# A square root as exp of half a logarithm, with new orders and banks, in a macaron block on 8 cores

## The chip, the cores and the metric

The kernel runs on the 8 cores of one Trainium2 chip. The sixteen sequences are split two to a core; the cores run the same program on their own two sequences and don't talk to each other. The metric is the device time in microseconds (us) of the slowest core; lower is better. Profiles are of one execution, on its slowest core.

## What is computed

Two transformer layers (local attention and a gated feed-forward) before and after a recurrence, each added to the input; `_ln` stands for the reference's layer norm:

```python
x = x + 0.5 * _L0_ffn_ref(_ln(x), ...)          # call 0: two layers
x = x + _L0_attn_ref(_ln(x), ...)               # the recurrence
x = x + 0.5 * _L0_ffn_ref(_ln(x), ...)          # call 1: the same two layers

# the recurrence
gate_x = sigmoid(block_diag_linear(x, ig_w, ig_b))
gate_a = sigmoid(block_diag_linear(x, ag_w, ag_b))
log_a = -8.0 * gate_a * softplus(a_param)
a2 = exp(2.0 * log_a)
multiplier = sqrt(clip(1.0 - a2, 1e-07))
normed_x = x * gate_x * multiplier
p_prefix = clip(exclusive_cumprod(exp(log_a)), 1e-07)
h = p_prefix * cumsum(normed_x / p_prefix)

# a layer: 8 heads of 64, windows of 64 tokens that see themselves and the one before
q, k, v = split(shift_token(x) @ wqkv)
q, k = rotary_xpos(l2norm(q) * qs, l2norm(k) * ks)
x = x + local_attention(q, k, v) @ wo
h = layernorm(shift_token(x)) @ w1 + b1
x = x + (a(h) * gelu(g(h))) @ w2 + b2
```

Shapes: x is (16, 512, 128), all in float32.

## The kernel before

**Tiles.** A core's two sequences of 512 tokens are cut in four tiles of 128 tokens. A *unit* is one tile of one sequence in one layer of one call: 32 units, numbered 0 to 31. A *pair* is the same tile of both sequences: 16 pairs, 0 to 15. Units 0 to 15 and pairs 0 to 7 are call 0, the others call 1. Pairs 4 to 7 end call 0, and for each of them the recurrence runs once, for tile 0, 1, 2, 3. The input of call 1 for a tile is ready when the recurrence of that tile is.

**Stages of a unit.** `qk` and `values` (three matmuls each for a float32 product in two halves, L506 to L508), `rope_q` and `rope_k` on DVE (L984), `squares` on ACT (L710), `square_sums` on DVE (L991), `clamp`, `norms`, `refine` for the l2 norm, `rotate_q` and `rotate_k` on POOL (L884), `norm_k` (L903), transposes `turn_q` and `turn_k` on PE (all transposes are L530), `copy_q` and `copy_k` on ACT, `scores` on PE (L556, L557), `row_least` on DVE (mask and row minimum, L1002), `less` on POOL (the subtraction S, L910), transposes `probs_0` and `probs_1`, exponentials `exps` on ACT (L746), `times_v` on PE (L579), `invert` and `spread` on DVE, `turn_o`, `copy_out`.

**Stages of a pair.** `out_proj` (L595), `residual` (Ym, L1030), `mid`, `mid_stats`, `inverse_std` on POOL (it ends with nmr, L920), `mid_norm` on ACT (nb, L759), `norm_T`, `copy_norm` (mT), `hidden` (L615), `gelu` on ACT (L774), `gated` on DVE (L1052), `down` (L631), `result`.

**Stages of the recurrence, for one tile.** `x_after`, `x_stats`, `x_aggr` (DVE), `x_std` (POOL: xrs, L925), `x_norm` (DVE: xn, L1151), `x_T` (PE), `copy_x` (ACT: R_n), `gates` (PE, L664), `gate_tanh` (ACT, L790), `decays` (ACT: R_m, L799), `one_less` (DVE, L1167), `multiplier` (ACT: the root, L804), `weigh` (POOL, L937), `sums_of_gate`, `floor` (DVE), `prefixes` (ACT, L810 and L812), `weigh_2`, `sums` (DVE: scans to R_S, L1145), `state` (DVE: R_h, L1200), `back` (PE: transpose of R_h), `x2`, `y_stats`, `y_aggr` (DVE), `y_std` (POOL: yrs), `y_norm` (DVE: yn), `y0_T` (PE), `copy_y0` (ACT: Y), `hi` (ACT: hT), `lo` (POOL: hT_lo, L877), and then `qk` of the second call.

**The order.** Each engine walks a list of its own that is written out as numbers: `PE_AT`, `ACT_AT`, `DVE_AT`, `POOL_AT`, `SP_AT` give each stage's place for each unit, pair or tile, and `in_order` sorts them. An engine works its list in order and waits on semaphores; it never lets a later step pass one that waits. `BANK` gives the PSUM bank (0 to 7) of each result, and a matmul waits until the bank's last reader is through (`free`).

**Table sets.** ACT holds one set of function tables. `tables(name)` writes a load (L695) into the list when the wanted set isn't the one loaded. The functions in use lie in three sets: exp and log (`LOG_EXP`), gelu and tanh (`GELU_TANH`), and the root (`SQRT`). Copies and squares need no load.

Of the kernel before, what the change touches and what calls it, by code (L numbers as in the profile page):

```python
# [10 lines left out]
ACT = mybir.ActivationFunctionType  # L11
# [24 lines left out]
    UNIT: dict(qk="1 2 11 15 21 28 33 57 79 84 100 112 127 133 151 168 212 218 226 236 248 260 266 282 288 319 322 337 "  # L36
            "341 349 361 372",
         values="4 6 9 12 16 27 30 59 81 85 103 115 130 145 153 165 213 223 225 234 253 256 269 284 300 326 330 340 "
                "347 365 366 375",
         turn_q="3 14 25 29 43 55 66 72 89 98 119 131 136 150 166 190 220 229 246 254 264 278 281 293 313 331 338 "  # L40
                "346 355 368 379 383",
         turn_k="7 18 26 34 48 60 67 87 93 105 117 132 141 158 171 193 224 232 245 257 274 286 294 302 320 332 343 "
                "354 364 374 385 393",
         scores="10 24 31 38 54 64 74 94 95 109 124 135 149 163 174 195 227 235 251 262 276 291 296 306 323 335 345 "
                "357 369 377 389 396",
         probs_0="17 35 37 46 65 71 88 101 107 118 140 143 164 170 187 199 233 240 255 267 283 297 303 312 329 342 "
                 "356 363 382 390 402 404",
         probs_1="20 36 42 49 69 73 90 106 114 121 142 146 169 176 188 202 237 241 258 268 287 298 307 314 333 348 "
                 "359 376 384 392 403 406",
         times_v0="22 39 41 52 75 77 96 110 122 125 147 154 172 179 191 203 238 243 263 272 289 304 309 317 350 352 "  # L50
                  "370 380 394 397 407 409",
         times_v1="23 40 45 53 76 78 97 111 123 126 148 155 173 180 192 204 239 244 265 273 290 305 310 318 351 353 "
                  "371 381 395 398 408 410",
         turn_o="32 44 50 56 80 82 102 113 128 129 156 159 181 183 205 207 247 249 270 277 299 308 316 321 358 360 "
                "386 387 401 405 413 414"),
# [38 lines left out]
    ONCE: dict(round_wq="0",  # L94
         round_wk="4",
         round_wv="5",
         round_next="21",
         half_bias="70",
         exp_of_a="1",
         gain_of_w1="44")}  # L100
# [1171 lines left out]
```

## Time and profile before

| | us |
|---|---|
| median of 3 runs | 372.97 |
| lowest and highest | 372.39 to 373.15 |
| the profiled execution, its own time | 371.33 |
| its span from first to last instruction, slowest core | 369.5 |
| span of the 8 cores | 368.8 to 369.5 |
| busy: PE, DVE, ACT, POOL | 335.8, 317.0, 268.5, 264.4 |
| ACT table loads | 36, 46.2 in all |

The profiled execution has a time of its own, which is more than its span by what lies before the first and after the last instruction, and it was somewhat faster than the median. In a list of instructions in order of time, each row gives the start from the span's beginning, the duration (of several merged instructions where there is an x2 or more), the engine, the line, the operation, what it writes and reads, and in brackets how long the engine had been idle before it and what it waited for. Instructions of one engine overlap a little.

### The profile page before, as it was taken

What the parts mean: (1) busy time and instruction counts of PE and PEld (TensorE: products, weight loads), DVE (VectorE), ACT (ScalarE), POOL (GpSimd) and SP (SyncE); (2) the same over time, 40 slices, a digit from 0 to 9 for tenths busy, and PEclk for the clock granted to TensorE, in tenths of its full rate; (3) what the DMA queues carried; (4) which work ended last, traced back from release to release, by engine and by line L of the source; (5) the groups of instructions that cost most, each with busy time, mean ns of one, the idle gap of its engine ahead of it and who ended that gap; (6) DMA issues with size and microseconds to landing.
All of it is one profiled execution on the core that took longest, in us unless ns stands there. A gap on an engine that the chain in (4) does not pass through costs nothing.

```text
span 369.5 us, 9919 instructions; the slowest of 8 cores (368.8 to 369.5 us)
## 1 busy us (share of the span) xinstructions
PE 335.8 (91%) x3544; PEld 274.4 (74%) x3544; DVE 317.0 (86%) x1059; ACT 268.5 (73%) x553; POOL 264.4 (72%) x414
## 2 busy tenths in 40 slices
PE   0678999999999999998888778999999999999996
PEld 0457778888888888786665556788888788888874
DVE  3989799978888977988989999998978899987554
ACT  3477586978876877688889985797856996793651
POOL 4689999957977875835347886889766798886220
PEclk9989999999999999999998999999999999999999
DMA  6953100002001101000010210200010211110001
GB/s 158 311 158 85 31 19 3 14 4 58 17 17 31 30 16 32 17 2 1 2 29 0 62 31 0 60 17 11 6 33 2 56 32 32 33 28 3 17 0 43
DMA packets 8865, 13.84 MB, mean 37 GB/s; under 512 B 1264, under 2 KB 3952, under 8 KB 8816
## 3 DMA queue, kind: packets, MB, share of 16 engines
q1 hardware_dynamic: 8816, 13.21, 14.2%
q8 instruction: 28, 0.46, 0.5%
q14 instruction: 21, 0.17, 0.2%
HBM read 5.23 MB, written 0.52 MB: 16 GB/s over the span
## 4 chain that ended last, share of the span: by engine, by line
PE 62%; DVE 14%; POOL 12%; ACT 5%; issue 5%; DMA 1%; SPq 0%; DVEq 0%; POOLq 0%; ACTq 0%
PE banks L530 16%; PE banks L615 11%; PE banks L579 7%; PE banks L595 6%; PE banks L556 5%; PE banks L631 5%; PE banks L506 4%; POOL rot L884 4%; PE banks L508 3%; PE banks L507 3%; POOL S L910 2%; DVE S L1002 2%; DVE ss L991 1%; ACT L695 1%; DMA small<-in_small 1%
## 5 line engine op out<-in xcount | busy, mean ns | idle before, releaser
L884 POOL TENSOR_TENSOR rot<-rot,rsin 128x512 f32<-128x512 f32 x64 | 82.2, 1290 | 6.1 <-DVE rsin L984 6.1
L1002 DVE CUSTOM_DVE_ANT_0 S<-banks,cst,rn 128x128 f32<-128x128 f32 x256 | 72.6, 345 | 9.3 <-PE banks L557 8.7
L910 POOL TENSOR_TENSOR S<-S,mn 128x512 f32<-128x512 f32 x64 | 66.7, 1047 | 15.0 <-DVE mn L1002 14.7
L746 ACT ACTIVATE PT<-banks 128x512 f32<-128x512 f32 x64 | 37.4, 598 | 16.5 <-PE banks L530 16.2
L506 PE MATMUL banks<-wqkv_hi,hT 128*128 128x512 f32 x96 | 45.0, 469 | 4.3 <-POOL hT_lo L877 3.2
L710 ACT ACTIVATE sq<-banks 128x512 f32<-128x512 f32 x64 | 36.4, 598 | 17.2 <-PE banks L508 10.4
L695 ACT ACT_TABLE_LOAD x36 | 46.2, 1283 | 3.5 <-POOL Va L872 2.9
L984 DVE TENSOR_TENSOR rot<-banks,rope 128x512 f32<-128x512 f32 x64 | 43.6, 681 | 4.2 <-ACT sq L710 3.8
L615 PE MATMUL banks<-mT,w 128*128 128x256 f32 (+1 forms) x192 | 44.6, 382 | 0.7 <-ACT mT L689 0.7
L984 DVE TENSOR_TENSOR rsin<-banks,rope 128x512 f32<-128x512 f32 x64 | 43.5, 680 | 0.0
L530 PE MATMUL banks<-cst,rot 128*128 128x128 f32 x256 | 39.3, 281 | 3.2 <-POOL rot L884 1.8
L530 PE MATMUL banks<-cst,S 128*128 128x128 f32 x256 | 38.2, 276 | 4.0 <-POOL S L910 2.6
L508 PE MATMUL banks<-wqkv_lo,hT 128*128 128x512 f32 x96 | 39.3, 409 | 0.0
L507 PE MATMUL banks<-wqkv_hi,hT_lo 128*128 128x512 f32 x96 | 39.0, 406 | 0.0
L615 PEld LDWEIGHTS banks<-mT,w 128*128 128x128 f32 (+1 forms) x192 | 33.0, 178 | 7.9 <-ACT mT L689 1.2
L991 DVE TENSOR_REDUCE ss<-sq 128x16 f32<-128x1024 f32 x32 | 38.6, 1207 | 0.0
L579 PEld LDWEIGHTS banks<-Va,PT 128*64 128x64 f32 x512 | 32.2, 137 | 8.2 <-issue 6.2
L579 PE MATMUL banks<-Va,PT 128*64 128x65 f32 x512 | 36.4, 224 | 1.7 <-DVE rsin L984 0.8
L530 PEld LDWEIGHTS banks<-cst,rot 128*128 128x128 f32 x256 | 30.0, 144 | 9.4 <-POOL rot L884 2.7
L579 PE MATMUL banks<-Vb,PT 128*64 128x65 f32 x512 | 36.5, 224 | 0.0
L530 PEld LDWEIGHTS banks<-cst,S 128*128 128x128 f32 x256 | 29.1, 140 | 9.5 <-POOL S L910 4.4
L556 PE MATMUL banks<-KT,QT 64*64 64x128 f32 x512 | 35.1, 276 | 0.2 <-DVE rsin L984 0.2
(127 smaller groups left out, 812.1 us busy)
## 6 DMA issues: line engine op xcount, KB each, us to landing
Va<-Vb SPq DMA_DIRECT2D x56, 130.0 KB, 2.3
w_in<-in_wqkv SPq DMA_DIRECT2D x3, 256.0 KB, 5.7
w_in<-in_wqkv SPq DMA_DIRECT2D x1, 768.0 KB, 9.0
w<-in_w SPq DMA_DIRECT2D x2, 341.0 KB, 8.1
xs<-in_x SPq DMA_DIRECT2D x4, 128.0 KB, 7.3
wo<-in_wo SPq DMA_DIRECT2D x1, 512.0 KB, 7.0
rope<-in_consts SPq DMA_DIRECT2D x1, 512.0 KB, 8.7
out<-xs SPq DMA_DIRECT2D x4, 128.0 KB, 1.8
```

What stands on the lines that cost most here:

```text
L506: pe.matmul(o, hi, wqkv_hi[:, u.layer, cols], start=True, stop=False)
L507: pe.matmul(o, lo, wqkv_hi[:, u.layer, cols], start=False, stop=False)
L508: return pe.matmul(o, hi, wqkv_lo[:, u.layer, cols], start=False, stop=True)
L530: m = pe.transpose(banks[bank][:, P * c:P * (c + 1)], chunk, ident)
L556: pe.matmul(o[0:64], q[:, 0:64], ka, start=True, stop=True)
L579: m = pe.matmul(banks[bank][keys, (DH + 1) * h:(DH + 1) * (h + 1)], PT[:, u.par, half, h, keys], v[:, u.seq, u.tile, 4 * half + h, :], sta ...
L615: m = pe.matmul(banks[bank][0:rows, WIDE * n:WIDE * (n + 1)], w1[:, p.layer, HID * n + first:HID * n + first + rows], mT[:, p.par, :], sta ...
L695: act.preload_act_table_set(name)
L884: pool.tensor_tensor(c4[:, heads], c4[:, heads], s4[:, heads, 1::-1, :], ALU.add).then_inc(po_add, 1)
L910: pool.tensor_tensor(s4, s4, least, ALU.subtract).then_inc(po_S, 1)
L984: m = dve.tensor_tensor(buf[:, u.par, 512 * n:512 * (n + 1)].rearrange("p (h d) -> p h d", d=DH), q3, table, ALU.mult)
L1002: m = dve.tensor_tensor_reduce(S[:, u.par, half, h % 4, :], banks[bank_of("scores", u.n, e)][:, P * j:P * (j + 1)], mask, rn[:, u.n % 4, h ...
```

## The change

`multiplier` no longer uses the square root. It computes a logarithm of the same argument, waits for it with a new semaphore `ac_lm`, and takes the exponential of half of it, both from the set that holds exp and log. The set `SQRT` is gone. The numbers in `PE_AT`, `ACT_AT`, `DVE_AT`, `POOL_AT` and the digits in `BANK` are all new (`SP_AT` isn't); of these tables a few lines stand for all.

```diff
-LOG_EXP, GELU_TANH, SQRT = "natural_log_exp_and_others", "gelu_and_others", "sqrt_and_others"
+LOG_EXP, GELU_TANH = "natural_log_exp_and_others", "gelu_and_others"
...
             def multiplier(p):
-                tables(SQRT)
+                tables(LOG_EXP)
                 act_once.wait_ge(dv_m, p.ended + 1)
-                act.activation(R_m[:], R_m[:], ACT.Sqrt, scale=-0.25).then_inc(ac_m, 1)
+                act.activation(R_m[:], R_m[:], ACT.Ln, scale=-0.25).then_inc(ac_lm, 1)
+                act_once.wait_ge(ac_lm, p.ended + 1)
+                act.activation(R_m[:], R_m[:], ACT.Exp, scale=0.5).then_inc(ac_m, 1)
...
-         multiplier="163 177 194 205",
-         prefixes="160 176 190 212"),
+         multiplier="166 174 191 209",
+         prefixes="160 177 193 215"),
...
-    BETWEEN: dict(x_T="177 196 211 228",
-         gates="182 198 214 230",
-         back="201 216 231 250"),
+    BETWEEN: dict(x_T="177 196 210 226",
+         gates="182 198 213 228",
+         back="199 214 229 252"),
```

In the changed file lines 804 and 806 are the logarithm and the exponential, and every line after them is two further down than before.

On ACT, in the recurrence of tile 0: the decay (R_m from R_gate), the prefixes (R_rec, R_pc), two exponentials (PT), the table load and the root before:

```order
L799 ACTIVATE R_m<-R_gate,decay 128x256
L810 ACTIVATE R_rec<-R_L 128x256
L812 ACTIVATE R_pc<-R_L 128x256
L746 ACTIVATE PT<-banks23 128x512
L746 ACTIVATE PT<-banks45 128x512
L695 ACT_TABLE_LOAD
L804 ACTIVATE R_m<-R_m 128x256
L689 ACTIVATE QT<-banks67 128x4x128
L759 ACTIVATE nb<-banks01,nmr,rs 128x128 x2
L689 ACTIVATE KT<-banks01 128x4x128
```

and after:

```order
L799 ACTIVATE R_m<-R_gate,decay 128x256
L812 ACTIVATE R_rec<-R_L 128x256
L814 ACTIVATE R_pc<-R_L 128x256
L746 ACTIVATE PT<-banks01 128x512
L746 ACTIVATE PT<-banks67 128x512
L689 ACTIVATE KT<-banks01 128x4x128
L689 ACTIVATE QT<-banks67 128x4x128
L759 ACTIVATE nb<-banks01,nmr,rs 128x128 x2
L804 ACTIVATE R_m<-R_m 128x256
L806 ACTIVATE R_m<-R_m 128x256
```

The load is gone, the copies of K and Q and the normalisation nb stand ahead of the multiplier, and the multiplier is two instructions. In tile 1 the multiplier moved the other way, from behind two copies to OT and the prefixes to a place ahead of them.

On PE, in the recurrence of tile 1, after the scores of unit 15: the gates' product, the transposes of S for unit 15 (banks<-cst,S), the down projection of pair 6 (gT,w2) and the transpose of R_h, before:

```order
L664 MATMUL banks67<-R_n,gate_w 128x256 x2
L530 MATMUL banks23<-cst,S 128x128 x4
L631 MATMUL banks23<-gT,w2 128x256 x3
L530 MATMUL banks67<-cst,R_h 128x128 x2
L530 MATMUL banks67<-cst,S 128x128 x4
```

after:

```order
L664 MATMUL banks67<-R_n,gate_w 128x256 x2
L530 MATMUL banks23<-cst,R_h 128x128 x2
L530 MATMUL banks23<-cst,S 128x128 x4
L631 MATMUL banks45<-gT,w2 128x256 x3
L530 MATMUL banks67<-cst,S 128x128 x4
```

The transpose of R_h moved ahead of the first transpose of S and of the down projection. A little further on PE, at the hand-over of tile 0 to call 1, before:

```order
L530 MATMUL banks23<-cst,w_in 128x128 x2
L530 MATMUL banks67<-cst,O 128x128 x4
L595 MATMUL banks45<-OT,wo 128x256 x4
L530 MATMUL banks23<-cst,yn 128x128 x2
L530 MATMUL banks67<-cst,Ym 128x128 x2
L530 MATMUL banks01<-cst,xn 128x128 x2
L506 MATMUL banks67<-wqkv_hi,hT 128x512
```

after:

```order
L530 MATMUL banks45<-cst,w_in 128x128 x2
L530 MATMUL banks23<-cst,O 128x128 x4
L530 MATMUL banks67<-cst,yn 128x128 x2
L595 MATMUL banks45<-OT,wo 128x256 x4
L530 MATMUL banks23<-cst,xn 128x128 x2
L530 MATMUL banks01<-cst,Ym 128x128 x2
L506 MATMUL banks45<-wqkv_hi,hT 128x512
```

The transpose of yn (`y0_T`) moved ahead of the output projection of pair 7.

On POOL, around the inverse deviation xrs of tile 0, before:

```order
L920 TENSOR_TENSOR nmr<-nm,rs 128x2
L923 TENSOR_SCALAR xmv<-xmv 128x2
L925 TENSOR_TENSOR xrs<-xmv,half_neg 128x2
L910 TENSOR_TENSOR S<-S,mn 128x512
L884 TENSOR_TENSOR rot<-rot,rsin 128x512 x2
L910 TENSOR_TENSOR S<-S,mn 128x512 x2
```

after:

```order
L922 TENSOR_TENSOR nmr<-nm,rs 128x2
L912 TENSOR_TENSOR S<-S,mn 128x512
L925 TENSOR_SCALAR xmv<-xmv 128x2
L927 TENSOR_TENSOR xrs<-xmv,half_neg 128x2
L912 TENSOR_TENSOR S<-S,mn 128x512 x2
L886 TENSOR_TENSOR rot<-rot,rsin 128x512
```

The subtraction of unit 13 moved ahead of xrs, and those of unit 14 ahead of the rotations of unit 15.

## Rows read from the trace of the kernel before

**Rows 1.** Busy time by stretch: start:end, length, busy us by engine, clock, DMA

```profile
core 1: us, PE busy (x) PEld busy (x) DVE busy (x) ACT busy (x) POOL busy (x), PEclk, DMA share, GB/s
0.00:50.00 50.00, 34.32 (x277) 26.08 (x278) 39.83 (x129) 28.86 (x63) 40.09 (x64) 0.97 0.51 140
50.00:150.00 100.00, 99.71 (x1156) 84.69 (x1155) 87.47 (x303) 76.72 (x161) 79.04 (x123) 1.00 0.09 21
150.00:186.00 36.00, 31.61 (x335) 25.33 (x333) 32.17 (x113) 29.04 (x57) 18.43 (x32) 1.00 0.03 6
186.00:236.00 50.00, 41.01 (x360) 30.89 (x364) 48.93 (x141) 40.44 (x80) 35.70 (x55) 0.97 0.15 33
236.00:355.00 119.00, 118.84 (x1381) 100.05 (x1374) 101.61 (x360) 89.06 (x187) 89.84 (x140) 1.00 0.09 21
355.00:369.50 14.50, 10.35 (x49) 7.42 (x48) 6.96 (x19) 4.34 (x11) 1.31 (x4) 1.00 0.09 27
```

**Rows 2.** Groups of ACT, 150 to 236 us: busy us, mean ns, idle before

```profile
L695 ACT ACT_TABLE_LOAD x14 | 18.0, 1283 | 0.2
...
L799 ACT ACTIVATE R_m<-R_gate,decay 128x256 f32<-128x256 f32 x4 | 2.4, 595 | 0.0
L804 ACT ACTIVATE R_m<-R_m 128x256 f32<-128x256 f32 x4 | 1.7, 417 | 0.0
```

**Rows 3.** ACT in order of time, tiles 0 and 1: start, us, instruction

```profile
167.40 1.28 ACT L695 ACT_TABLE_LOAD   x1
168.69 0.42 ACT L804 ACTIVATE R_m<-R_m 128x256 f32<-128x256 f32 x1
...
169.49 0.80 ACT L759 ACTIVATE nb<-banks,nmr,rs 128x128 f32<-128x128 f32 x2
...
182.75 1.28 ACT L695 ACT_TABLE_LOAD   x1
...
184.43 0.77 ACT L689 ACTIVATE Y<-banks 64x256 f32<-64x256 f32 x2
```

**Rows 4.** PE in order of time, 156 to 187 us

```profile
156.11 0.44 PE L530 MATMUL banks<-cst,xn 128*128 128x128 f32 x2 [0.66 <-DVE xn L1151]
...
175.84 0.63 PE L530 MATMUL banks<-cst,S 128*128 128x128 f32 x4
...
182.18 1.99 PE L595 MATMUL banks<-OT,wo 128*128 128x256 f32 x8 [0.69 <-ACT OT L689]
184.01 0.38 PE L530 MATMUL banks<-cst,yn 128*128 128x128 f32 x2
...
185.40 0.38 PE L530 MATMUL banks<-cst,xn 128*128 128x128 f32 x2
186.50 0.50 PE L506 MATMUL banks<-wqkv_hi,hT 128*128 128x512 f32 x1 [0.72 <-POOL hT_lo L877]
```

**Rows 5.** DVE in order of time, tiles 0 and 1

```profile
153.78 2.28 DVE L1151 TENSOR_SCALAR xn<-xs,xmv,xrs 128x128 f32<-128x128 f32 x2 [0.21 <-POOL xrs L925]
...
170.49 1.00 DVE L1151 TENSOR_SCALAR xn<-xs,xmv,xrs 128x128 f32<-128x128 f32 x2 [1.15 <-POOL xrs L925]
...
176.79 0.41 DVE L1200 TENSOR_TENSOR R_h<-R_pc,R_S 128x256 f32<-128x256 f32 x1
```

**Rows 6.** POOL in order of time, behind xrs of tile 0 and at nmr

```profile
153.71 1.04 POOL L910 TENSOR_TENSOR S<-S,mn 128x512 f32<-128x512 f32 x1
154.71 2.50 POOL L884 TENSOR_TENSOR rot<-rot,rsin 128x512 f32<-128x512 f32 x2
...
169.15 0.20 POOL L920 TENSOR_TENSOR nmr<-nm,rs 128x2 f32<-128x2 f32 x1
```

**Rows 7.** Writers of xn and of R_S: ns min/median/max; mean ns of xn

```profile
L1151 DVE TENSOR_SCALAR xn<-xs,xmv,xrs x8: 334/543/1322, 153.8 to 203.0; 128x128 f32<-128x128 f32 x8
...
L1145 DVE TENSOR_TENSOR_SCAN R_S<-R_gx,R_S,zero_col x6: 450/465/1433, 186.4 to 223.5; 128x128 f32<-128x128 f32 x6
...
L1151 DVE TENSOR_SCALAR xn<-xs,xmv,xrs 128x128 f32<-128x128 f32 x8 | 5.5, 724 | 1.5 <-POOL xrs L925 1.5
```

More of the change, by code:

```diff
@@ L35 @@
 PE_AT = {
[L36 to L55, printed above, removed]
@@ L121 @@
+    PAIR: dict(lo="2 12 24 32 62 78 93 113 141 149 168 180 195 213 233 243",
+         inverse_std="51 58 74 96 111 123 133 142 179 197 217 228 252 270 274 275"),
+    BETWEEN: dict(x_std="125 134 140 151",
+         weigh="135 139 152 167"),
+    NORMS: dict(y_std="0 4 7 11 138 145 161 177"),
     ONCE: dict(rest_wq="1",
@@ L123 @@
          rope_rest="15",
[L124 removed]
+         rope_1="36")}
 DVE_AT = {
[L126 to L139 removed]
@@ new lines @@
+    PAIR: dict(residual="52 61 80 105 122 138 160 193 251 272 297 308 337 355 371 375",
+         mid_stats="54 63 83 108 124 141 161 195 255 275 300 312 339 358 372 377",
+         mid_aggr="57 64 84 109 126 142 162 196 256 276 301 313 340 359 373 378",
+         gated="65 79 94 123 135 156 176 205 269 286 309 320 353 374 379 382",
+         result="68 85 96 128 137 158 180 207 274 290 314 323 357 376 381 384"),
+    BETWEEN: dict(x_stats="143 164 189 212",
+         x_aggr="146 166 190 214",
+         x_norm="148 169 192 218",
+         one_less="167 183 211 232",
+         sums_of_gate="157 179 206 234",
+         floor="159 181 209 236",
+         gated_x="165 187 203 228",
+         weigh_2="172 191 217 241",
+         sums="174 194 219 243",
+         state="175 198 220 245",
+         x2="177 200 224 247"),
@@ L159 @@
+    NORMS: dict(y_stats="0 5 9 15 178 201 227 248",
+         y_aggr="1 7 11 18 182 204 229 252",
+         y_norm="2 12 16 23 188 208 233 254"),
     ONCE: dict(least_a="3",
-         rest_wv="8",
-         rope_0="7",
-         norm_of_w1="26",
+         rest_wv="13",
+         rope_0="6",
+         norm_of_w1="27",
          softplus="4",
-         rest_next="30"),
-    LAST: dict(x_after="139 161 183 210 364 380 383 385")}
+         rest_next="29"),
+    LAST: dict(x_after="139 163 186 210 366 380 383 385")}
@@ L168 @@
     LAST: dict(store="0 0 0 0 32 33 34 35")}
[L170 to L179 removed]
+BANK = dict(qk=("56573671343466055123530663650506", "47024057027507337646754734102624"),
+            values="42437432301741220561116240411442", turn_q="56016735052724267306441235357021",
+            turn_k="55211445665460613540352553171527",
+            scores=("46512243635076666432557301315242", "35243027421327235761076257030464"),
+            probs_0="57621073035707130222356657443155", probs_1="72023672271247773447515121673200",
+            times_v=("02000606224404420266044420606642", "13111717335515531377155531717753"),
+            turn_o="73607116525651031022102725171346", out_proj="3064443557075712", mid="4514310104061072",
+            norm_T="2121620010267237", hidden=("6425700616245001", "3516131030410412", "1250515461366330"),
+            down="6400724323263544", x_T="5121", gates="0722", back="2412", turn_x="04534631", y0_T="02017776",
+            bias_of_w1="3")
 def bank_of(stage, n, j=0):
```

185 lines of the change are left out of this document (85 added, 100 removed).

## The prediction

> **What bounds the kernel now.** I read the busy time by stretches first. TensorE (PE) works 335.85 of 369.5 us, and its idle time lies in three places: 15.68 us before 50 us, 13.38 us between 150 and 236 us (4.39 + 8.99), and 4.15 us after 355 us; in the 219 us between these it idles 0.45 us [rows 1]. Where PE has no gap, another order of the same matmuls gives nothing. The middle is the hand-over from the first feed-forward call over the recurrence to the second call, and all four square roots stand there.
>
> From 186 to 236 us VectorE (DVE) is busy 48.93 of 50 us and ScalarE (ACT) 40.44 [rows 1]. DVE sets the pace there, so what ACT saves in that stretch goes to ACT's waits. Only what starts that stretch earlier, or takes time off DVE in it, reaches the end. Before it, from 150 to 186 us, DVE waits 3.83 us and PE 4.39 us [rows 1]: the chain of a tile through DVE, GpSimd (POOL), PE and ACT sets the pace, and there a table load can be on the path.
>
> **What the change takes from ACT and adds.** ACT executes 14 table loads from 150 to 236 us, 1.283 us each [rows 2]. The changed order has 8 there and 30 instead of 36 in all: four loads of the root's set go, and two of the four reloads behind them (for the other two tiles another load followed the root anyway). Off ACT: 6 x 1.283 = 7.70 us. Added: four Exp of 128x256. The root itself takes 0.417 us on that shape and the Exp of the decay, with a per-partition scale and bias, 0.595 us [rows 2]; the new Exp takes two immediates, so it is nearest to the first. It must wait for the Ln before it, so it can't overlap with it: I take 0.45 us each, 1.8 us, between 1.7 and 2.6. ACT gains 5.9 us net. If all of it were on the path the time would fall by 5.9 us; if none, by nothing. The places decide.
>
> The row behind a load starts 0.01 us after it ends: 167.40 + 1.28, then 168.69 [rows 3]. The Trainium skill's page "ScalarE: Activation LUTs", section "What ACT_TABLE_LOAD costs", adds a drain of about 1380 ns and says 2.66 us a switch, by which six would free 16 us of ACT; the rows have the 1.283 us of that page and not the drain, so the measurement decides.
>
> **Tile 0 of the recurrence.** The load at 167.40 stands between two exponentials and the root, and behind it waits the normalisation of a pair (nb, 169.49) [rows 3]. That one also needs nmr from POOL, which ends at 169.15 + 0.20 = 169.35 [rows 6]. So the load cost it 0.14 us and no more. The copy of K goes ahead of nb in the new order and the scores of unit 15 can start over a microsecond earlier, but DVE stands at xn of the second tile, which waits 1.15 us for POOL [rows 5], and POOL's order ahead of it is unchanged. I take 0.1 us.
>
> **Tile 1.** The load at 182.75 and the root push the copy to Y, which starts at 184.43 [rows 3]. But the transpose of yn (y0_T) that this copy reads runs only at 184.01, behind the eight matmuls of the output projection at 182.18 [rows 4]. Removing the load alone would have given nothing here. The new order puts the transpose ahead of the projection and the root's two steps ahead of two copies to OT, and both blocks go together. From Y on the path is: hT, hT_lo, the query product of the second call at 186.50, for which PE waited 0.72 us [rows 4]. The next thing late is what PE has ahead of it: xn's transpose, which ends at 185.40 + 0.38 = 185.78 [rows 4], so I let the product start 0.7 us earlier, and DVE, whose next work is the rotation tables' product on it, enter its full stretch 0.7 us earlier.
>
> **Tiles 2 and 3.** Four of the six saved loads lie from 199 to 215 us. DVE doesn't wait there [rows 1]: 0 us. What hides the added Exp is that same cover; if it were gone the four would cost at most 1.8 us.
>
> **What the orders move besides.** POOL had a subtraction S and two rotations right behind xrs of tile 0, and xn of that tile ran beside them: 2.28 us for two instructions [rows 5, 6]. The same instruction takes between 0.334 and 1.322 us, median 0.543 [rows 7]. The new order does the subtraction of unit 13 ahead of xrs, and behind xrs come two subtractions for unit 14 whose input DVE only makes after xn, so POOL is still: 2.28 falls to some 0.67 us. Against that, the subtraction ahead (1.04 us) makes xrs later by up to that much: 1.61 - 1.04 = 0.6 us, about the 0.66 us that PE waits for xn at 156.11 [rows 4]. I take 0.6 us.
>
> The Trainium skill's "Advanced Engine Details and Errata" says in "VectorE Performance Modes" that the second port of the Vector engine to SBUF is shared with GpSimd and the two block each other; the spread in rows 7 agrees with that.
>
> In the start the lists are much reordered (qk 2 and 3 ahead of values 2 and 3, rotate_q 0 ahead of y_std 2, y_norm 1 ahead of rope_k 0). POOL is the pacemaker there, with the same work in total; PE's idle time is mostly before 20 us, behind the first loads. I find 1 us gained for the second tile's input and 1 us lost for rope_k 0: 0, between -0.7 and +0.7. After 355 us PE waits 4.15 us of 14.5 [rows 1] in a chain that both orders share: 0. Banks: no wait of PE above comes from one, so 0.
>
> **Sum.** 0.6 + 0.1 + 0.7 = 1.4 us off. The profiled execution has a span of 369.5 us and a time of 371.33 us, so 1.83 us lie around the span: 368.1 of span, 369.9 of its own time. That execution was 1.64 us under the median of 372.97, so in terms of the median 371.6 us.
>
> **Rivals.**
>
> *A, the forecast, 371.6 us, chance 0.42.*
>
> *B, off the path: 372.9 us, chance 0.22.* nmr, xrs and the output projection arrive when they did, and the 0.6 us at the entry is eaten by the later xrs. For it: the first load cost 0.14 us only, DVE is full afterwards. Against it: two waits of PE, 0.66 and 0.72 us, have their cause moved.
>
> *C, slower: 374.4 us, chance 0.20.* The transpose of R_h (back 0) now stands ahead of a transpose of S and of the down projection (probs_0 15, down 6). Before, those two began at 175.84, and R_h came from DVE at 176.79 to 177.20 [rows 4, 5]. If R_h comes no earlier, PE stands 1.4 us with the down projection behind it. The root of tile 0 is also later than before, since it now follows nb: nb's two end at 170.29, and Ln and Exp end near 171.2, where the root ended at 169.11 [rows 3]; weighing on POOL, the sums and R_h hang on it, up to 0.7 us more. Together 2.1 us against the 0.6 + 0.1 gained, so +1.4. Against it: on DVE the product R_h is moved ahead of three gated products (1.2 us), which should bring R_h to about 176.3. It decides from an R_h later than 177.2.
>
> *D, DVE's full stretch shrinks: 369.1 us, chance 0.16.* The eight xn take 0.724 us in the mean where the fastest took 0.334, an excess of 3.1 us, of which tile 0 has 1.6; the slowest scan to R_S took 1.433 us where the median is 0.465, 1.0 us more [rows 7]. Every one of these has another neighbour on POOL now. If the rest of both goes, 1.5 + 1.0 = 2.5 us come on top of A. For it speaks only that tile 0's pairing is dissolved; against it, that nothing in the new lists keeps POOL still beside the later tiles.
>
> **How the numbers follow.** The likeliest is A, 371.6. D lies below 369.3, C above 374; dropping the outer part of each leaves 369.3 to 374.2 for eight in ten. The gain has a floor in DVE's idle time from 150 to 236 us, 3.83 + 1.07 = 4.9 us, without D; C's price has its ceiling in the 2.1 us and the start's 0.7. About 0.2% (0.75 us) is what a measurement of this kernel can tell from no change. Faster by more: A but for its upper edge, D and a little of B, 0.58; within: most of B and the edges of A and C, 0.23; slower: C, 0.19.
>
> **What would show it.** Right: 30 table loads, 8 of them in the middle; xn of tile 0 near 0.7 us with PE's wait ahead of x_T gone; the query product of unit 16 near 185 us (1.4 us earlier than 186.50); DVE as full as before behind it; no new gap of PE in the start. Wrong: a gap of PE ahead of the transpose of R_h near 176 us (C); the product of unit 16 still at 186.5 (B); DVE's busy time in the middle down by 3 us or more, 1.6 of it in tile 0's xn (D); idle time of PE before 50 us off 15.7 by over 0.7.

## The result: 0.87% slower, and the profile after

| | before | after |
|---|---|---|
| median, us | 373.01 | 375.88 |
| lowest to highest | 372.39 to 373.15 | 375.72 to 376.57 |
| runs | 4 | 4 |

The ratio is 1.0087, interval 1.0074 to 1.0101: slower, by 2.9 us between the medians. The forecast was 371.6 us with 374.2 as its upper end, so the time lies outside the range. Comparisons here leave out runs in which one die was disturbed.

**The cores come apart.** Before, the eight spans lay between 368.8 and 369.5 us. The view of the cores of the changed kernel:

```profile
core 0: 371.8 us, clock 0.972
core 1: 370.9 us, clock 0.979
...
core 3: 373.7 us, clock 0.968
...
core 6: 374.1 us, clock 0.972
core 7: 369.5 us, clock 0.980
```

The best core is as good as before; the slowest is 4.6 us behind it, and the metric takes the slowest. So two cores have to be read: 7, which reaches the middle about when it did before, and 6, which comes late to it as well. Busy time by stretch, as in [rows 1], of core 7 and then of core 6:

```profile
core 7: us, PE busy (x) PEld busy (x) DVE busy (x) ACT busy (x) POOL busy (x), PEclk, DMA share, GB/s
0.00:50.00 50.00, 36.68 (x309) 28.91 (x311) 41.93 (x131) 30.54 (x66) 40.55 (x64) 0.93 0.51 138
...
150.00:186.00 36.00, 31.80 (x338) 25.83 (x337) 31.68 (x113) 27.53 (x56) 18.35 (x31) 1.00 0.02 6
186.00:236.00 50.00, 41.46 (x347) 31.76 (x349) 46.78 (x138) 36.34 (x80) 34.56 (x54) 0.93 0.12 29
```

```profile
core 6: us, PE busy (x) PEld busy (x) DVE busy (x) ACT busy (x) POOL busy (x), PEclk, DMA share, GB/s
0.00:50.00 50.00, 33.21 (x259) 26.05 (x260) 38.75 (x119) 26.73 (x59) 37.00 (x62) 0.90 0.46 130
...
186.00:236.00 50.00, 40.90 (x323) 31.18 (x322) 45.11 (x129) 33.96 (x74) 32.94 (x51) 0.90 0.12 28
```

In the middle DVE was busy for 48.93 of 50 us [rows 1]; now for 46.78 and 45.11. The engine that set the pace waits, and it has no less to do: over the whole span it is busy for 315.1 to 317.9 us on the eight cores, before for 316.7 to 318.1. The idle time of PE before 50 us was 15.68 us [rows 1], and is 16.79 on core 6 and 13.32 on core 7; the other seven cores before idled 13.1 to 14.3 us there.

**What did come as forecast.** ACT in the middle has 8 loads in place of 14 [rows 2], and 30 in all; xn of tile 0 takes 0.60 us for two instructions in place of 2.28 [rows 5], with no wait of PE ahead of its transpose. ACT's groups from 150 to 236 us, and DVE and then PE at the entry, core 7:

```profile
L695 ACT ACT_TABLE_LOAD x8 | 10.3, 1283 | 0.1
```

```profile
153.64 0.60 DVE L1153 TENSOR_SCALAR xn<-xs,xmv,xrs 128x128 f32<-128x128 f32 x2
```

```profile
154.47 0.38 PE L530 MATMUL banks<-cst,xn 128*128 128x128 f32 x2
```

**The hand-over, core 7.** PE in order of time, against [rows 4]. The names: yn, xn and Ym are transposes `y0_T` 4, `x_T` 2 and `mid` 7; wqkv is the query and key product of unit 16; R_n is `gates` 2, and from 204 us on xn and R_n are `x_T` 3 and `gates` 3; mT is `hidden` 7.

```profile
181.49 0.44 PE L530 MATMUL banks<-cst,yn 128*128 128x128 f32 x2 [0.95 <-DVE yn L1153]
181.77 1.89 PE L595 MATMUL banks<-OT,wo 128*128 128x256 f32 x8
184.38 0.44 PE L530 MATMUL banks<-cst,xn 128*128 128x128 f32 x2 [0.72 <-DVE xn L1153]
185.15 0.44 PE L530 MATMUL banks<-cst,Ym 128*128 128x128 f32 x2 [0.34 <-DVE Ym L1032]
185.35 0.48 PE L506 MATMUL banks<-wqkv_hi,hT 128*128 128x512 f32 x1
...
186.82 1.02 PE L664 MATMUL banks<-R_n,gate_w 128*128 128x256 f32 x4
188.64 0.44 PE L530 MATMUL banks<-cst,R_h 128*128 128x128 f32 x2 [0.79 <-DVE R_h L1202]
189.54 0.44 PE L530 MATMUL banks<-cst,nb 128*128 128x128 f32 x2 [0.46 <-ACT nb L759]
190.45 4.54 PE L615 MATMUL banks<-mT,w 128*128 128x256 f32 x12 [0.47 <-ACT mT L689]
...
204.17 0.44 PE L530 MATMUL banks<-cst,xn 128*128 128x128 f32 x2 [1.46 <-DVE xn L1153]
...
208.68 2.05 PE L664 MATMUL banks<-R_n,gate_w 128*128 128x256 f32 x4 [3.03 <-DVE rsin L986]
```

Before, on the same core, PE had these rows at the same places:

```profile
184.35 0.44 PE L530 MATMUL banks<-cst,Ym 128*128 128x128 f32 x2 [0.74 <-DVE Ym L1030]
...
185.72 0.50 PE L506 MATMUL banks<-wqkv_hi,hT 128*128 128x512 f32 x1 [0.72 <-POOL hT_lo L877]
...
187.90 1.02 PE L664 MATMUL banks<-R_n,gate_w 128*128 128x256 f32 x4
188.76 0.44 PE L530 MATMUL banks<-cst,nb 128*128 128x128 f32 x2
189.04 0.43 PE L530 MATMUL banks<-cst,R_h 128*128 128x128 f32 x2
189.67 2.88 PE L615 MATMUL banks<-mT,w 128*128 128x256 f32 x12 [0.21 <-ACT mT L689]
...
206.05 1.13 PE L664 MATMUL banks<-R_n,gate_w 128*128 128x256 f32 x4 [0.96 <-ACT R_n L689]
```

Three things are to be seen. The twelve matmuls of `hidden` 7 take 4.54 us where they took 2.88, on six of the eight cores (2.86 on cores 0 and 3): the granted clock is at its half level, 1.2 in place of 2.4 GHz, and ahead of them stand idle times of 0.79, 0.46 and 0.47 us, where before one product followed the other (the values' product of unit 16 stood ahead of the gates; in the new order it comes behind them, with seven steps between). The fourth tile's gates wait 3.03 us for a DVE read (rsin) that has nothing to do with gates: it reads the query product of unit 18, and both were given bank 2. And those gates run at half clock too, 2.05 in place of 1.13 us, on all eight cores.

The two slowest cores, 3 and 6, have a further slow product that core 7 has not: the output projection of pair 7, right behind the wait of 0.95 us for yn. It takes 3.02 and 3.40 us where the six others take 1.89 and all cores before 1.99. PE of core 6:

```profile
185.33 3.40 PE L595 MATMUL banks<-OT,wo 128*128 128x256 f32 x8
```

**The start, cores 6 and 1.** Two windows of each; the clock is the third number from the end:

```profile
core 6: us, PE busy (x) PEld busy (x) DVE busy (x) ACT busy (x) POOL busy (x), PEclk, DMA share, GB/s
16.00:22.00 6.00, 2.49 (x14) 1.68 (x14) 6.00 (x13) 3.15 (x9) 5.27 (x9) 0.98 0.78 265
22.00:28.00 6.00, 5.31 (x43) 3.95 (x42) 4.32 (x18) 3.51 (x10) 5.48 (x9) 0.50 0.51 131
```

```profile
core 1: us, PE busy (x) PEld busy (x) DVE busy (x) ACT busy (x) POOL busy (x), PEclk, DMA share, GB/s
16.00:22.00 6.00, 3.34 (x16) 1.78 (x15) 6.00 (x13) 3.33 (x9) 5.28 (x9) 1.00 0.75 246
22.00:28.00 6.00, 5.04 (x53) 3.85 (x51) 5.71 (x26) 5.25 (x13) 5.48 (x9) 1.00 0.53 141
```

From 16 to 22 us PE stands idle for 3.5 us on core 6 and 2.7 on core 1. Then core 6 is at half clock for all of 22 to 28 us and its DVE idles 1.68 us there; core 1 stays at full clock and its DVE idles 0.29 us. The idle time before does not by itself tell which core is hit: cores 0 and 3, which are at 0.50 and 0.56 between 20 and 30 us, idle 2.6 and 2.5 us from 16 to 22 us, no more than core 1. And half clock is not new there: before, all eight cores are at 0.76 to 0.84 between 20 and 30 us; now four are at 1.00, one at 0.83 and three at 0.50 to 0.66.

A mark that every kernel passes is the transposes of Ym of pair 2. Before, the eight cores start them at 89.5 to 90.3 us. After, five cores at 88.8 to 89.4; the three cores with a clock of 0.50 to 0.66 between 20 and 30 us start them at 91.6, 92.5 and 92.7, 2.4 to 3.5 us behind the mean of the five. The 0.7 us by which the five seem to be ahead of before are the mark's own: in the new list 29 products with wqkv stand ahead of it and before 30, and one such product, three matmuls that start 0.23 us apart, is 0.7 us. At equal work the five are level with before. The Trainium skill says in "TensorE: Matmul & The Clock Gate", Part 1, that the throttled state is the default and activity releases it. The rows agree as far as they go: each product at half clock here, 4.54 us for what takes 2.88, comes after idle times of PE.

### The profile page after: what moved, and what is told of

The parts are those of the page before. It is cut to its first block, busy times and chain, and to the rows that moved or that the text cites. A ratio compares the mean times of both kernels' runs of the same rounds, so it can differ in the third digit from the quotient of the medians.

```text
span 374.1 us, 9908 instructions; the slowest of 8 cores (369.5 to 374.1 us)
## 1 busy us (share of the span) xinstructions
PE 340.0 (91%) x3544; PEld 280.3 (75%) x3544; DVE 316.6 (85%) x1059; ACT 262.1 (70%) x551; POOL 263.7 (70%) x414
## 4 chain that ended last, share of the span: by engine, by line
PE 65%; DVE 13%; POOL 11%; issue 5%; ACT 3%; DMA 2%; SPq 0%; DVEq 0%; POOLq 0%
PE banks L530 17%; PE banks L615 10%; PE banks L579 7%; PE banks L595 7%; PE banks L556 6%; PE banks L631 5%; PE banks L506 4%; PE banks L508 4%; PE banks L507 4%; POOL rot L886 3%; POOL S L912 2%; POOL rot L905 2%; DMA small<-in_small 2%; DVE R_S L1147 1%; DVE S L1004 1%
## 5 line engine op out<-in xcount | busy, mean ns | idle before, releaser
L615 PE MATMUL banks<-mT,w 128*128 128x256 f32 (+1 forms) x192 | 46.5, 394 | 0.9 <-ACT mT L689 0.9
L615 PEld LDWEIGHTS banks<-mT,w 128*128 128x128 f32 (+1 forms) x192 | 34.1, 183 | 8.9 <-ACT mT L689 1.6
L579 PEld LDWEIGHTS banks<-Va,PT 128*64 128x64 f32 x512 | 33.0, 140 | 6.1 <-issue 5.5
L556 PE MATMUL banks<-KT,QT 64*64 64x128 f32 x512 | 36.3, 283 | 1.2 <-ACT KT L689 1.0
L557 PE MATMUL banks<-KT,QT 64*64 64x128 f32 x512 | 36.3, 283 | 0.0
```

The lines of the kernel that those rows point to most:

```text
L556: pe.matmul(o[0:64], q[:, 0:64], ka, start=True, stop=True)
L579: m = pe.matmul(banks[bank][keys, (DH + 1) * h:(DH + 1) * (h + 1)], PT[:, u.par, half, h, keys], v[:, u.seq, u.tile, 4 * half + h, :], sta ...
L615: m = pe.matmul(banks[bank][0:rows, WIDE * n:WIDE * (n + 1)], w1[:, p.layer, HID * n + first:HID * n + first + rows], mT[:, p.par, :], sta ...
```

## The experiments

The kernels are put together from the two lists: the start (to 50 us), the steady part (to 150), the entry of tiles 0 and 1 (to the query product of unit 16 at 186), the middle, and the rest, each with its own banks. Their tables are set in fewer lines, so the matmul helpers have line numbers 39 to 41 lower in them than in the changed kernel. Ratios are to the kernel before, with intervals.

**1 and 2. Formula alone, orders alone.** `f_only` is the kernel before with

```diff
-                tables(SQRT)
+                tables(LOG_EXP)
-                act.activation(R_m[:], R_m[:], ACT.Sqrt, scale=-0.25).then_inc(ac_m, 1)
+                act.activation(R_m[:], R_m[:], ACT.Ln, scale=-0.25).then_inc(ac_lm, 1)
+                act_once.wait_ge(ac_lm, p.ended + 1)
+                act.activation(R_m[:], R_m[:], ACT.Exp, scale=0.5).then_inc(ac_m, 1)
```

and `orders_sqrt` the changed kernel without these lines.

> The kernel before with the root as Exp of half the Ln and nothing else: every order and every bank as before. Theory O (the loss is in the new orders and banks, the formula is harmless): tile 0 and 1 lose a load, but in this order Y of tile 1 still waits for its transpose behind the output projection, so 372.4 to 373.1 us, the same as before within 0.2%. Rival F (the formula itself costs: two dependent passes of ACT ahead of the multiplier on the way to the weighing): 374 us or more, most of the +2.9 us.

> The other half: the new orders and banks of the changed kernel, with Sqrt as before. Theory O: as slow as the changed kernel or slower, 375.9 to 377 us (the loads of the root's table set come back where DVE is not always waited for). Rival F: about 373 us.

Measured: 0.9993 (0.9982 to 1.0004) and 1.0150 (1.0126 to 1.0175). The formula costs nothing and brings next to nothing in the old order; the loss is in the orders and banks. Not expected: in the new orders the formula is worth 0.6% (1.0150 against 1.0087). With the root those lists have 37 table loads, without it 30; that lists laid out without the loads suffer from them would explain it, but it was not tested.

**3 to 5. Which part of the list.** `start_old` takes the start from before, `start_new` takes nothing but the start from the changed kernel.

```diff
 # start_old: lists and banks of
-start: after   steady: after   entry: after   middle: after   rest: after
+start: before  steady: after   entry: after   middle: after   rest: after
```

> The changed kernel with the first 50 us of all four lists (and their banks) as before; from there on everything of the changed kernel. Theory S (the start of the changed kernel has gaps of PE after which the granted clock of some cores falls, and these cores come 3.2 us later into the middle): the slowest core loses that, about 373 us, and the spans of the eight cores lie within 1.5 us of each other instead of 4.6. Theory M (the loss is in the middle, bank wait of 3.03 us and the matmuls at half clock, and the cores' spread comes from there as well): 375.5 us or more, no change.

> The kernel before with the formula and only the first 50 us of the lists and banks of the changed kernel. Theory S: slowest core late by up to 3 us, about 375.5 us, with cores apart by 3 us or more and a granted clock below 0.9 in the first 50 us of the slow ones. Theory M: 372.5 to 373.1 us, the cores together.

Measured: `start_old` 1.0046 (1.0029 to 1.0063), its cores within 1.6 us. So about half of the loss goes with the start, as theory S has it, and half stays: neither theory alone is enough. `start_new` gave 1.0247 (1.0225 to 1.0269) and is no test: at its seam the transposes of O of unit 4 got the bank of the query product next to them, and PE waited 4.07 us at 80 us. `start_free` mends that with one digit.

```diff
-turn_o: unit 4 in bank 0
+turn_o: unit 4 in bank 1
```

> start_new with one bank digit changed: the transposes of O of unit 4 sat in the bank of the query product next to them and TensorE waited 4.07 us at 80 us; now they go to bank 1. Left is the new order of the first 50 us alone. Theory S (the gaps of TensorE in the new start let the granted clock of some cores fall at 20 to 34 us, and the slowest core sets the time): 1.003 to 1.008 of before, the spans of the cores 2 us or more apart. Theory M: within 0.2% of before, the cores together.

Measured: 1.0078 (1.0057 to 1.0098), cores 1.9 us apart in the profiled run. It bears S out in sign, but over a microsecond of it is the seam again (from pair 0 to pair 2 its cores take 32.0 us where before took 31.4 with a product of 0.7 us more in between), so its size isn't used.

**6 and 7. The idle stretch of the start, filled with work of no use.** Both are the changed kernel whole; `values` of unit 0 had waited 1.01 us for bank 4.

```diff
-values: unit 0 in bank 4
+values: unit 0 in bank 3                       # st_bank and st_thrice
+                for _ in range(2 if u.n == 0 else 0):        # st_thrice only
+                    times_wqkv(banks[bank], u, 2)
                 times_wqkv(banks[bank], u, 2).then_inc(pe_v, 1)
```

> The changed kernel whole, with the values' product of unit 0 in a free bank (3 in place of 4, where it waited 1.01 us for a VectorE read) and done three times: 1.4 us of TensorE work of no use in the gap ahead of the third transpose of yn at 21.4 us. Theory S (idle of TensorE between 16 and 21 us lets some cores' clock fall): the half level at 21 to 28 us is gone from all cores or nearly all, the spans come together, and 1.0087 of before falls by 0.4 to 0.8%. Rival (the clock falls by something else than TensorE's gaps there, so that it is chance which core is hit): still 2 or 3 cores in 8 late by over 2 us, 1.007 to 1.010.

> The changed kernel with only the bank of the values' product of unit 0 moved (3 in place of 4). The product starts 1.01 us earlier and the idle time moves from ahead of it to behind it, with the same total. Theory S by the sum of idle time: no change, 1.007 to 1.010, two or three cores late. If it is the wait itself that costs: below 1.006.

Measured: `st_thrice` 1.0042 (1.0028 to 1.0057), `st_bank` 1.0082 (1.0067 to 1.0097) against the changed kernel's 1.0087. In `st_bank` the clock between 20 and 30 us is 0.66 on four of the eight cores; in `st_thrice` it is 0.96 or more on all, and they reach pair 2 at 88.1 to 90.2 us. Core 4 of `st_thrice`:

```profile
core 4: us, PE busy (x) PEld busy (x) DVE busy (x) ACT busy (x) POOL busy (x), PEclk, DMA share, GB/s
16.00:22.00 6.00, 4.32 (x21) 2.99 (x21) 6.00 (x13) 3.23 (x9) 5.29 (x9) 1.00 0.65 230
22.00:28.00 6.00, 5.05 (x52) 3.74 (x50) 5.71 (x26) 5.26 (x13) 5.48 (x9) 1.00 0.46 114
```

Six matmuls whose result nobody needs, with the digit, take 0.45% off the time, and 0.40% against `st_bank`, which has the digit alone. That is the start's share, shown by an edit that changes nothing but what PE does in its idle time: the gap, not a place in the list, is the cause. Moving the gap without filling it does nothing. The other kernels say the same. In the five with the new start and no filler (the changed kernel, `orders_sqrt`, `start_new`, `start_free`, `st_bank`) 14 of 40 cores are at 0.66 or less between 20 and 30 us; in the three with the filler (`st_thrice` and, below, `all_repairs` and `old_middle`) none of 24 is below 0.95. What decides which core is hit stays open.

The spans did not come together as expected: in `st_thrice` they still lie between 368.9 and 371.8 us. Five of its cores have the slow output projection of pair 7, 2.94 to 3.58 us.

**8 to 10. The middle: the bank of the fourth gates, and a first try at the filler.** From here the base is `start_old`, so that the start's scatter is out of the way.

```diff
-gates="0722"
+gates="0723"                                   # so_gates, so_both
-PE: gates 2, back 1, norm_T 7, hidden 7, down 7, qk 17, turn_x 3, y0_T 5, values 16
+PE: gates 2, values 16, back 1, norm_T 7, ...  # so_fill, so_both; values 16 in bank 1
```

> start_old with one digit changed: the gates' product of the fourth tile goes to bank 3 in place of bank 2. In start_old it waits 3.03 us for a VectorE read of the query product of unit 18 in bank 2, and then takes 2.05 us at half clock. Theory G (this wait is one of the two losses of the middle): the product starts about 3 us earlier and takes 1.03 us, the gates' part of ScalarE ceases to wait, and the time falls from 1.0046 of before by 0.5 to 1.5 us, to 1.001 to 1.003. Rival V (VectorE is what is full there and it reads at the same pace): the wait goes and the time stays at 1.0046 within 0.2%.

> start_old with the values' product of unit 16 put back between the gates of the third tile and the transposes of R_h (with three bank digits exchanged so that it has a free bank). In start_old TensorE has gaps of 0.78, 0.45 and 0.47 us there, and hidden.7 behind them takes 4.54 us at half clock. Theory H (the missing filler lets the clock fall, and the 1.7 us of the slow matmuls are then waited for by VectorE): hidden.7 takes 2.9 us again and the time falls by 0.5 to 1.7 us. Rival N (the gaps come from R_h and nb and the clock falls in spite of the filler, or the 1.7 us are hidden): no change beyond 0.2%.

> start_old with both edits, the bank of the fourth gates and the values' product. Theories G and H together: the two add, 1.0046 falls to about 0.998 to 1.000, and if the entry's gain of 1.4 us is then kept, a little below before. Under V and N: 1.0046 as start_old.

Measured: 1.0034 (1.0023 to 1.0045), 1.0083 (1.0068 to 1.0098), 1.0055 (1.0043 to 1.0068). The digit brought 0.12% on `start_old`, within the intervals, and 0.28% between `so_fill` and `so_both`, outside them but for their edges: worth something, far less than the 3.03 us of the wait. The reason is in core 0 of `so_gates`:

```profile
206.96 1.13 PE L623 MATMUL banks<-R_n,gate_w 128*128 128x256 f32 x4
...
212.07 0.50 PE L465 MATMUL banks<-wqkv_hi,hT 128*128 128x512 f32 x1 [2.24 <-DVE mn L963]
```

The gates come early and at full clock, and PE then waits 2.24 us for the next DVE read: theory V for the greater part. (`hidden` 7 takes 4.54 us on this core and on core 5, and 2.86 us on the six others.) `so_fill` missed by my own choice of bank: bank 1 held Ym's transposes until ACT's nb had read them, and PE waited 1.67 us for that at 191 us.

**11 and 12. The filler again, in two ways.** Both on `so_gates`: `so_fill3` puts `values` 16 at the same place in bank 3, which is free there, and ACT's copy of it where it was before the change; `so_twice` moves nothing and does the third tile's gates two times.

```diff
-                for n in (1, 0):
+                for n in (1, 0) * (2 if p.ended == 2 else 1):      # so_twice, in gates
```

> so_gates with the values' product of unit 16 between the gates of the third tile and the transposes of R_h, in bank 3, which is free there (in so_fill it waited 1.67 us for bank 1), and ScalarE's copy of it between nb and mT as before the change. Theory H (the missing filler lets the clock fall): hidden.7 takes 2.9 in place of 4.54 us, and 1.0034 falls by 0.3 to 0.45% to about 1.000. Rival N: hidden.7 still at half clock, or at full clock without the time following: 1.0025 to 1.004.

> so_gates with the four matmuls of the third tile's gates done twice (the same result, 1 us of work with no bank, no wait and no reader of its own), in the gap of 0.79 us ahead of the transposes of R_h. Theory H: 1 us more work on TensorE makes the kernel faster, since hidden.7 behind it stays at full clock, 2.9 in place of 4.54 us: 1.000 to 1.002. Rival N (what the engine did in this gap is not what the clock goes by): hidden.7 at 4.5 us, R_h's transposes 0.2 us later, 1.0034 to 1.004.

Measured: both 1.0015 (1.0003 to 1.0028 and 1.0003 to 1.0027) against 1.0034 of `so_gates`. PE of core 5 of `so_twice`:

```profile
187.38 1.89 PE L623 MATMUL banks<-R_n,gate_w 128*128 128x256 f32 x8
...
191.00 2.86 PE L574 MATMUL banks<-mT,w 128*128 128x256 f32 x12 [0.47 <-ACT mT L648]
...
205.16 0.69 PE L489 MATMUL banks<-cst,xn 128*128 128x128 f32 x2 [3.24 <-DVE xn L1112]
...
207.70 2.08 PE L623 MATMUL banks<-R_n,gate_w 128*128 128x256 f32 x4
```

`hidden` 7 is back at 2.86 us, on all eight cores of both kernels, with two of the three idle times ahead of it still there. Since only two of eight cores of `so_gates` had it slow, the count over all kernels says more: where nothing fills the gap of 0.79 us (the changed kernel, `orders_sqrt`, `start_old`, `so_gates`, `st_thrice`, `st_bank`) it is slow on 30 of 48 cores, and where something that need not wait does (`so_fill3`, `so_twice` and, below, `mid_first`, `qk_first`, `all_repairs`) on none of 40. Filling that one gap is enough. One microsecond more work makes the kernel 0.7 us faster; the intervals overlap at their edges, but two different fillers give the same. Much of the 1.7 us that the matmuls gained is not seen at xn of tile 3: its transpose comes 115.5 us behind Ym of pair 2, in `so_gates` 115.1, PE waits 3.24 us for it in place of 1.45, and the next gates run at half clock. The gain stands at Ym of pair 8, 143.1 us behind pair 2 in the mean of the cores against 143.6. Which of the steps between brings it I did not follow.

**13 and 14. The entry alone.** The kernel before with the formula and the new order of tiles 0 and 1.

```diff
-start: before  steady: before  entry: before  middle: before  rest: before
+start: before  steady: before  entry: after   middle: before  rest: before
+values: unit 16 in bank 1 (entry_new), in bank 6 (entry_free)
```

> The kernel before with the formula, and of the new orders only the stretch of tiles 0 and 1 (150 to 186 us; the scores of unit 13 to the query product of unit 16) with its banks. The forecast's own steps alone: xn of tile 0 at 0.7 us in place of 2.28, y0_T ahead of the output projection, the query product of unit 16 over 1 us earlier. If they hold and are kept, 0.9960 to 0.9975 of before (1.4 us less than the 0.9993 of the formula alone would be 0.9955). Rival B of the forecast (eaten behind 186 us, since VectorE's stretch is not shortened): 0.999 to 1.000.

> entry_new with one bank digit changed. At its end the values' product of unit 16 sat in bank 1, which the mid step's pair held until ScalarE's nb had read it, and TensorE waited 2.54 us there with the gates of the third tile behind it; now it goes to bank 6, free since unit 15. Theory K (bank waits of one digit are what costs; the new order of tiles 0 and 1 is good): 1.0108 of before falls by 2.5 us or more, to 0.995 to 0.999. Rival E (the order of tiles 0 and 1 itself costs): it stays above 1.003.

Measured: `entry_new` 1.0108 (1.0092 to 1.0125), with this wait on core 5, by the view of waits:

```profile
PE banks L465 <- ACT nb L718: 2.6, 1, 2.6
```

One digit again. `entry_free` has only two runs to go by, 373.12 and 373.21 us, beside a kernel before of mostly 371.6 to 373.3: about 1.002, without an interval. The digit was worth some 3 us, as theory K has it; but K's 0.995 to 0.999 isn't there. The new entry alone, without that wait, gives nothing, where the forecast's gain should have shown best. `entry_free`, core 0:

```profile
174.99 0.44 PE L489 MATMUL banks<-cst,R_h 128*128 128x128 f32 x2 [0.99 <-DVE R_h L1161]
180.21 0.66 PE L489 MATMUL banks<-cst,O 128*128 128x128 f32 x4 [0.72 <-DVE O L983]
181.82 0.44 PE L489 MATMUL banks<-cst,yn 128*128 128x128 f32 x2 [0.96 <-DVE yn L1112]
184.71 0.44 PE L489 MATMUL banks<-cst,xn 128*128 128x128 f32 x2 [0.72 <-DVE xn L1112]
185.49 0.44 PE L489 MATMUL banks<-cst,Ym 128*128 128x128 f32 x2 [0.34 <-DVE Ym L991]
```

R_h of tile 0 comes over 2 us earlier than on the same core of `f_only` (174.99 against 177.45), and ten microseconds later Ym of pair 7 comes later (185.49 against 184.97). In between PE waits for DVE at each step of the new order; DVE has the same work as before, and as I read it, what it does earlier for one chain it does later for the other. The query product of unit 16 does start earlier, 95.6 us behind Ym of pair 2 where it is 96.1 in `f_only`; but the spans of the three cores on which that holds (0, 3 and 4) are 369.5 to 369.7 us, no shorter than the 368.6 to 369.6 of `f_only`.

On the five other cores it is worse, and this is a cause that I had overlooked. The clock falls behind the wait for yn, as on cores 3 and 6 of the changed kernel; the product comes 96.5 to 96.8 us behind pair 2, and the spans are 370.2 to 371.3 us. Core 5:

```profile
182.48 3.48 PE L554 MATMUL banks<-OT,wo 128*128 128x256 f32 x8
```

In the 13 kernels with the transpose of yn ahead of the output projection, the projection takes 2.9 to 3.6 us on 29 of 104 cores and 1.89 on the others; in the seven with the projection first it takes 1.99 or 2.00 us on all 56.

**15 and 16. Which of the two chains at the hand-over.** Both on `so_fill3`.

```diff
-PE: y0_T 4, out_proj 7, x_T 2, mid 7, qk 16
+PE: out_proj 7, y0_T 4, mid 7, x_T 2, qk 16    # mid_first, the order of before
+PE: y0_T 4, out_proj 7, qk 16, x_T 2, mid 7    # qk_first, with gates="0753", x_T 2 in 0, qk 16 in 2
```

> so_fill3 with two pairs of TensorE steps exchanged at the hand-over, as before the change: the output projection ahead of the transpose of yn, and the transposes of Ym ahead of those of xn. Theory P (the pair's own feed-forward through mid.7 and hidden.7 is on the path, and the new order made it wait 0.95 us for yn): Ym's transposes 0.5 us or more earlier against those of the tile before, and the time falls from 1.0015 to 0.998 to 1.0005. Rival Q (the query product of unit 16 is the path, as forecast): it comes later again and the time rises to 1.002 or more.

> so_fill3 with the query and key products of unit 16 moved ahead of the transposes of xn and Ym, behind which they waited for 1.05 us though their input was there at 184.6 us (three bank digits exchanged so that they find a free bank). Theory Q: product 1.3 us earlier and the time falls by 0.2% or more to below 1.000. Theory P: mid.7 is pushed back 0.3 us and the transposes of xn by 1 us, and the time stays at 1.0015 or rises.

Measured: 1.0009 (0.9998 to 1.0019) and 1.0022 (1.0011 to 1.0032), against 1.0015. The two differ from each other by 0.13% in the direction of theory P; neither differs from `so_fill3` beyond its interval. By marks: from Ym of pair 2 to Ym of pair 7 it is 94.8 us before, which makes 95.5 with the product of 0.7 us that these lists have behind pair 2; 96.0 to 96.7 in `so_fill3`, with the slow projection on three cores; 95.6 or 95.7 in `mid_first`, with none. Of the 0.7 us in the mean that `mid_first` wins there, 0.5 is given back by pair 8 (46.7 to 46.9 us from pair 7 to pair 8 on seven cores of `so_fill3`, 47.0 to 47.7 on seven of `mid_first`). Theory Q is out: in `qk_first` the query product starts 94.9 to 95.9 us behind pair 2 where `so_fill3` has 96.2 to 96.9, and the time is no lower.

**17 and 18. Everything at once, and a mix.** `all_repairs` is the changed kernel with `st_thrice`, the bank of the gates, `so_fill3` and `mid_first`; `old_middle` keeps start and steady part of the changed kernel with `st_thrice`, and is as before from 150 us on.

```diff
+start: after (values 0 three times)  steady: after  from 150 us: before   # old_middle
```

> The changed kernel with every repair at once: the values' product of unit 0 in bank 3 and done three times, the gates of the fourth tile in bank 3, the values' product of unit 16 between the gates of the third tile and the transposes of R_h, the output projection ahead of the transpose of yn and Ym's transposes ahead of xn's. Theory: the causes add. With the old start the middle's repairs gave 1.0009, and st_thrice has its slowest core about where the old start has it: 1.000 to 1.002. Rival (a further cause is in the new orders that none of these touches): above 1.003.

> The formula, the new orders up to 150 us with the values' product of unit 0 done three times in a free bank, and from 150 us on the order and banks of before (two bank digits changed at the seam). If the 0.6 us that the undisturbed cores win by 90 us hold and the slowest core isn't hit by the half clock, 0.997 to 0.999 of before, the best of all. If the slowest core still has it (st_thrice: up to 1.7 us between the cores at 90 us), 0.999 to 1.001.

Measured: 0.9996 (0.9984 to 1.0008) and 1.0002 (0.9992 to 1.0012). Five small repairs take the changed kernel from 1.0087 to where the kernel before is. Nothing found beats it: `f_only`, at 0.9993, has the interval's upper end above 1. `old_middle` missed its better forecast because the 0.6 us that it counted on were the mark's, as said above: at Ym of pair 7, where its list has the work of before and the filler ahead of it, its cores stand at 184.2 to 185.6 us and before at 184.3 to 185.1.

## Why the prediction was wrong, step by step

- **Loads and xn of tile 0: right.** 30 loads, 8 in the middle, 1.283 us each; xn 0.60 us, forecast 0.67. The formula in its own right was costed between nothing and 5.9 us and is worth 0.3 us or nothing (`f_only`).
- **"The start: 0, between -0.7 and +0.7": the worst step.** On the five cores that were not slowed the term held: at equal work they are level with before. Missing was that idle time of PE around 20 us can cost clock, on some cores and not on others, and that the slowest core counts. It is 2.4 to 3.5 us on three cores, and 0.45% of the time by `st_thrice`. I had listed "idle time of PE before 50 us off 15.7 by over 0.7" as a sign of failure, and on core 6 it is off by 1.1 (and on core 7, the best, by 2.4 the other way); but I had priced that sign by its microseconds and not by the clock that follows.
- **"Banks: no wait of PE above comes from one, so 0": wrong.** That no bank wait stood in the profile before says only that the old digits were good. All digits were new, and one of them made a wait of 3.03 us. What it is worth was smaller than the wait, 0.1 to 0.3%, as DVE is behind it anyway. My own seams made three more, of 4.07, 2.54 and 1.67 us, each out of one digit.
- **"I let the product start 0.7 us earlier": the mechanism was half right.** yn's transpose did move up by over a microsecond. But it now stands ahead of the output projection, where in [rows 4] it stood behind, and waits 0.95 us for yn, and the projection waits with it. With the 0.7 us of the mark taken out, Ym of pair 7 comes 0.6 us later against pair 2 (96.1 us where 95.5 would be level) and the query product, which stands behind xn and Ym in PE's list, 0.6 us earlier (96.3 where 96.9 would be level; 185.35 us on core 7, before 185.72), not 1.4. I followed the chain that the change shortens and not the one that it lengthens, and I did not see that the wait ahead of the projection can cost clock, which it does on the two slowest cores. In `entry_free` no part of the 1.4 us reaches the end, with the clock kept or not.
- **"Tiles 2 and 3: 0 us": wrong.** That four saved loads bring nothing there held. But I took the full DVE as given and looked for no gap of PE in the new list; the values' product taken out of the gap at 188 us cost 1.7 us of matmul time on six of eight cores, and putting it or another filler back brought 0.19% of the whole (`so_twice`, `so_fill3`).
- **The rivals.** C said slower, 374.4 us, for a PE wait at the transpose of R_h. That wait exists, 0.93 us, but at 174.7 us, since R_h comes earlier; so C's sign was right, but by luck: R_h wasn't late. Whether this wait helps the clock to fall at the projection behind it was not tested. D's condition, DVE's busy time down by 3 us, is met on four cores (45.1 to 45.8 us), for a reason opposite to D's: DVE waits. D's price had an error too: two of the six scans in [rows 7] were slow, not one, and after the change two are slow again on core 7 (last section).

The parts add up: the start 0.4 to 0.45%, the filler 0.19%, the gates' bank 0.1 to 0.3%, the order of the hand-over 0 to 0.1%; 0.9% in sum by `all_repairs` (1.0087 to 0.9996). How the last three share their half exactly is not settled, since their intervals touch.

## What to carry to other kernels

Where an order is rewritten, look in PE's new list for places where nothing stands ready to run, and price each not at its own length but at the matmuls behind it at half clock, even if only some cores pay it; a product with no deadline belongs there. New bank numbers are a change of their own: for every result, ask who last reads its bank and where that reader stands in its own engine's list. And when a step is moved up on a full engine, name the step it has passed and follow that one to the end as well. When two orders are compared at a mark, count the work ahead of the mark in both.

## What the hardware showed that I had not expected

- Useless matmuls pay. Six of them in the start take 0.40% off the time (0.45% with the bank digit), four in the middle 0.19%.
- The same program on eight cores falls into two groups: with the new start and no filler, the clock between 20 and 30 us is at 0.66 or less on one to four cores and not on the others. In the changed kernel the three such cores end at 371.8, 373.7 and 374.1 us and the five others at 369.5 to 370.9. The same happens 160 us later, at the output projection of pair 7, on none to five cores of a kernel that has the transpose of yn ahead of it. A metric that takes the slowest core turns such a chance into a loss.
- Which scans are slow moved with the order. Before, both scans of tile 3 took 1.39 and 1.43 us (they are two of the six in [rows 7]) and those of tile 2 0.47 and 0.45. Now those of tile 3 take 0.48 and 0.46 us and both of tile 2 are slow, on core 7, beside two rotations of POOL. DVE and then POOL in order of time:

```profile
204.03 2.84 DVE L1147 TENSOR_TENSOR_SCAN R_S<-R_gx,R_S,zero_col 128x128 f32<-128x128 f32 x2
```

```profile
203.93 2.66 POOL L886 TENSOR_TENSOR rot<-rot,rsin 128x512 f32<-128x512 f32 x2
```

The median scan was 0.465 us; here it is 1.42 each in the mean, and the read that the gates waited for is the third instruction behind them on DVE.
